# One kernel of attention and a gated scan: gates and sums by readiness, the second half's group norm by token halves

**Trace summary.** The page is one execution under the profiler, slowest core; times in us unless marked ns, Lnnn a source line. Parts: engine busy times, 40 slices in busy tenths (PEclk is TensorE's granted clock), DMA queues, the critical chain, the costliest instruction groups (busy, mean ns, idle before and its releaser), DMA issues.

```text
span 119.1 us, 2574 instructions; the slowest of 8 cores (115.6 to 119.1 us)
## 1 busy us (share of the span) xinstructions
PE 103.3 (87%) x924; PEld 70.2 (59%) x924; DVE 86.4 (73%) x207; ACT 64.6 (54%) x206; POOL 48.3 (41%) x94
## 2 busy tenths in 40 slices
PE   6999979999999999998886988999998397884990
PEld 2355867767747575766544545676867344451880
DVE  0346889787988979697954445975999997368852
ACT  4022688979697959797693071027254005604830
POOL 0000175747375685757474000151988682000000
PEclk9999999999999999999997699999999959999999
DMA  1990999960000000000000000000000000000002
GB/s 49 233 190 24 171 303 298 345 241 0 0 6 0 0 3 6 0 0 6 3 0 0 6 0 0 0 0 0 3 0 0 0 6 0 0 0 0 0 0 88
DMA packets 1980, 5.89 MB, mean 49 GB/s; under 512 B 432, under 2 KB 1584, under 8 KB 1840
## 3 DMA queue, kind: packets, MB, share of 16 engines
q1 hardware_dynamic: 1680, 5.40, 16.1%
q10 hardware_dynamic: 288, 0.33, 1.4%
HBM read 5.47 MB, written 0.26 MB: 48 GB/s over the span
## 4 chain that ended last, share of the span: by engine, by line
PE 51%; DVE 18%; ACT 9%; issue 8%; POOL 6%; DMA 5%; ACTq 0%; DVEq 0%
PE bank L777 13%; PE bank L760 6%; PE bank L1270 5%; POOL probs L400 5%; DMA params_sb<-params_dram 5%; ACT probs L591 4%; PE bank L731 4%; DVE neg_max L466 3%; PE bank L246 3%; PE bank L148 3%; PE bank L1362 2%; DVE xj L1007 2%; DVE pT L497 2%; PE bank L1442 2%; PE bank L707 2%
## 5 line engine op out<-in xcount | busy, mean ns | idle before, releaser
L400 POOL TENSOR_SCALAR probs<-probs,recip 128x256 f32<-128x256 f32 x64 | 29.6, 478 | 21.5 <-DVE recip L472 21.3
L591 ACT ACTIVATE probs<-bank,neg_max 128x256 f32<-128x256 f32 x64 | 29.8, 495 | 4.0 <-DVE neg_max L466 4.0
L731 PE MATMUL bank<-cd,qq 64*128 64x256 f32 x128 | 23.4, 384 | 0.3 <-ACT qq L599 0.2
L466 DVE TENSOR_REDUCE neg_max<-bank 128x2 f32<-128x512 f32 x32 | 21.0, 679 | 2.1 <-PE bank L731 1.2
L777 PE MATMUL bank<-pT,z 128*64 128x256 f32 x128 | 17.7, 415 | 0.4 <-ACT pT L617 0.3
L731 PEld LDWEIGHTS bank<-cd,qq 64*128 64x128 f32 x128 | 16.4, 187 | 1.5 <-ACT qq L599 0.6
L760 PE MATMUL bank<-ident,probs 64*128 64x64 f32 x256 | 13.0, 229 | 4.3 <-POOL probs L400 4.2
L497 DVE COPY pT<-bank 128x512 f32<-128x512 f32 x16 | 11.0, 687 | 7.2 <-PE bank L760 7.0
L760 PEld LDWEIGHTS bank<-ident,probs 64*128 64x128 f32 x256 | 10.7, 138 | 9.0 <-POOL probs L400 4.8
L591 ACT ACTIVATION_READ_ACCUMULATOR probs<-bank,neg_max 128x1 f32 x64 | 14.4, 226 | 0.0
L777 PEld LDWEIGHTS bank<-pT,z 128*64 128x64 f32 x128 | 8.7, 144 | 7.6 <-issue 3.1
(11 more groups left out here) (143 smaller groups left out, 162.1 us busy)
## 6 DMA issues: line engine op xcount, KB each, us to landing
params_sb<-params_dram SPq DMA_DIRECT2D x1, 3888.0 KB, 16.4
cd<-ctx_dram SPq DMA_DIRECT2D x2, 256.0 KB, 7.3
params_sb<-params_dram SPq DMA_DIRECT2D x1, 322.5 KB, 7.6
params_sb<-params_dram ACTq DMA_DIRECT2D x1, 260.0 KB, 5.6
X<-x_dram SPq DMA_DIRECT2D x1, 256.0 KB, 3.6
out_dram<-X SPq DMA_DIRECT2D x2, 128.0 KB, 1.7
params_sb<-params_dram ACTq DMA_DIRECT2D x1, 65.0 KB, 3.4
state_sb<-state_dram SPq DMA_DIRECT2D x1, 32.0 KB, 3.1
```

Source lines behind the costliest of these rows:

```text
L400: nc.gpsimd.tensor_scalar(row, row, recip[:, s, n:n + 1], 1.0, ALU.mult, ALU.mult)\
L466: nc.vector.tensor_reduce(neg_max[:, s, 2 * h:2 * h + 2], shape3(scores(g, h)), mybir.AxisListType.X, ALU.max, negate=True).then_inc(max_r ...
L591: nc.scalar.activation(probs[:, s, h, q, :], scores(g, h)[:, q * C:(q + 1) * C], ACT.Exp, bias=neg_max[:, s, n:n + 1], accum_out=sums[:, s ...
L731: ins = nc.tensor.matmul(scores(g, h)[:, q * C:(q + 1) * C], qq[HALF[h], m, v, q * P:(q + 1) * P], cd[HALF[h], m, :], start=True, stop=True)
```

**Old kernel.**

- median of 3 runs: 121.51 us (121.5, 121.51, 130.5)
- the profiled execution's own time: 120.89 us
- its span, first to last instruction, slowest core (core 5): 119.1 us
- spans of the 8 cores: 115.6 to 119.1 us
- busy: PE, PEld: 103.3 us (87%), 70.2 us (59%)
- busy: DVE, ACT, POOL: 86.4 us (73%), 64.6 us (54%), 48.3 us (41%)
- granted clock of PE, 40 slices, in tenths: 9999999999999999999997699999999959999999

**Computes.**

```
x = x + attention(groupnorm(x), context)           # softmax per row, 8 heads
xa = layernorm(x); sx = shifted(xa) - xa; xj = xa + sx * (maa_j + low rank mix)
w = exp(-exp(...)); r, k, v = projections;  g = silu(xg @ Wg.T)
step:  a = k v^T;  out = r (faaaa * a + s);  s = a + w * s         # over 64 tokens
y = (y - mean_head) * rsqrt(var_head + eps) * gn_w + gn_b
x = x + (y * g) @ Wo.T
xc = layernorm(x);  x = x + sigmoid(xr2 @ fWr.T) * (relu(xk2 @ fWk.T)**2 @ fWv.T)
```

**Modification.**

**Attention.** DVE's `invert_sums(b, 1)` goes ahead of `take_pT(a)`. Of the last unit's last two rows POOL normalises one and DVE the other (`normalise_last`, with a semaphore of its own that `turn` waits for). `low_inputs` is split in two: `low_differences` runs at the end of the turn `a` = 12, `low_sums` between the last two `take_pT`. Statistics, normalising and transposes of the first layer norm each come two units earlier, and the transposes go behind `attend(b)`; ACT's `affine` goes ahead of `take_pT(12)`.

**Scan.** On DVE `own_part(0)` and `ruk(1)` both come after step 4. On PE `project_gate(1)` and `sum_rs(0)` come after step 4, `add_own(0)` and `sum_ruk(1)` after step 5, `variance(0)` and `add_own(1)` after step 6. For c = 0 `sum_rs` now opens the accumulation of `y` and `add_own` closes it.

**Group norm and output.** c = 1 is done in two halves of 128 tokens (`GROUPS`). y is scaled and multiplied with the gate before the inverse deviation is known (`scale`), which leaves one multiplication behind it (`group_norm`). The bias goes its own way: POOL multiplies the gate with it (`gated_bias`), and PE adds that with a product of its own into the same banks. Idle products: the four ahead of the output product go, those ahead of the two transposes become 7 and 5 instead of 5 and 2.

```diff
-            take_pT(a)
-            invert_sums(b, 1)
+            invert_sums(b, 1)
+            if b == UNITS - 1:
+                normalise_last()
+            take_pT(a)
+            if b == UNITS - 1:
+                low_sums(nc, dve, shared, 0)
...
+        def normalise_last():
+            nc.vector.tensor_scalar(probs[:, 1, 1, 1, :], probs[:, 1, 1, 1, :], recip[:, 1, 3:4], None, ALU.mult)\
+                .then_inc(last_normalised, 1)
...
-            if a == UNITS - HP:
+            attend(a)
+            attend(b)
+            if a == UNITS - HP - 2:
                 pe.wait_ge(ride_taken, len(RIDES))
                 norm1.turn(nc, pe, norm_banks, ident, [0])
-            attend(a)
-            attend(b)
...
+        for n, c in enumerate((1, 0)):                                   # POOL, behind its last product with r
+            pool.wait_ge(S["gate_ready"], n + 1)
+            nc.gpsimd.tensor_scalar(gb[:, c, :], g[:, c, :], shared.gn_half[:, 1, c:c + 1], 1.0, ALU.mult, ALU.mult)\
+                .then_inc(S["gated_bias"], 1)
...
-                   1: [lambda: ruk(0)], 2: [lambda: v_low(1)], 3: [lambda: ruk(1)], 4: [lambda: own_part(0)],
+                   1: [lambda: ruk(0)], 2: [lambda: v_low(1)], 4: [lambda: own_part(0), lambda: ruk(1)],
...
+        gate(1)                                                          # DVE
+        gate(0)
+        scale(1)                                                         # yd = y * gn_w/2 * g, behind all squares
+        scale(0)
+        for at in range(len(GROUPS)):
+            group_norm(at)                                               # yd = yd * rstd
...
-                   4: [lambda: sum_ruk(1), lambda: add_own(0)],
-                   5: [lambda: sum_rs(0, range(PAIRS_OF_C)), lambda: project_gate(1)],
-                   6: [lambda: variance(0)],
-                   7: [lambda: add_own(1), lambda: sum_rs(1, range(2)), lambda: sum_rs(1, [2]),
-                       lambda: sum_rs(1, [3])]}
+                   4: [lambda: project_gate(1), lambda: sum_rs(0, range(PAIRS_OF_C))],
+                   5: [lambda: add_own(0), lambda: sum_ruk(1)],
+                   6: [lambda: variance(0), lambda: add_own(1)],
+                   7: [lambda: sum_rs(1, range(2)), lambda: sum_rs(1, [2]), lambda: sum_rs(1, [3])]}
...
         variance(1)
-        shared.keep_clock(nc, banks[2], 4)
-        token_product(output_bank, yd, W["Wo"], S["output_product"], S["gated"])
-        shared.keep_clock(nc, banks[4], 5)
+        variance(2)
+        for n, c in enumerate((1, 0)):
+            pe.wait_ge(S["gated_bias"], n + 1)
+            for b in range(TT):
+                add_output(b, gb, c, start=n == 0)
+        pe.wait_ge(S["gated"], 1)
+        for b in range(TT):
+            add_output(b, yd, 0)
+        for b in range(TT):
+            pe.wait_ge(S["gated"], b + 2)
+            add_output(b, yd, 1, stop=True).then_inc(S["output_product"], 1)
+        shared.keep_clock(nc, banks[4], 7)
         N2.turn(nc, pe, turn2[0], ident, [0])
-        shared.keep_clock(nc, banks[4], 2)
+        shared.keep_clock(nc, banks[4], 5)
         N2.turn(nc, pe, turn2[1], ident, [1])
```

More of the change, by code:

```diff
@@ L223, with low_differences, low_sums @@
 PAIR_SAMPLES = [slice(0, 2), slice(2, 4)]
-def low_inputs(nc, dve, shared, pair):
+def low_differences(nc, dve, shared, pair):
+    for c in range(CT):
+        shared.norm1.diff(nc, dve, c, PAIR_SAMPLES[pair], CT * pair)
+def low_sums(nc, dve, shared, pair):
     N1 = shared.norm1
     samples, done = PAIR_SAMPLES[pair], CT * pair
-    for c in range(CT):
-        N1.diff(nc, dve, c, samples, done)
     for c in range(CT):
@@ L396, in normalise @@
             pool.wait_ge(recip_ready, 2 * g + h + 1)
-            for q in range(QT):
+            for q in range(1 if (g, h) == (UNITS - 1, 1) else QT):
                 n = 2 * h + q
@@ L561, in vector @@
                 invert_sums(b + 2, 0)
-        low_inputs(nc, dve, shared, 0)
+            if m == B - 1 and v == 0:
+                low_differences(nc, dve, shared, 0)
         add_residual(B - 1)
@@ L629, in scalar @@
             m, v = divmod(a, HP)
+            if m == B - 1 and v == 0:
+                act.wait_ge(norm1.turned, CT)
+                norm1.affine(nc, act, norm_banks, shared.par("ln1_w"), shared.par("ln1_b"), PAIR_SAMPLES[0])
             take_pT(a)
@@ L639, in scalar @@
                 exps(b + 2, 1)
-            if m == B - 2 and v == 2:
+            if m == B - 2 and v == 0:
                 norm1.inverse_std(nc, act, shared.eps, 0)
-            if m == B - 1 and v == 0:
-                act.wait_ge(norm1.turned, CT)
-                norm1.affine(nc, act, norm_banks, shared.par("ln1_w"), shared.par("ln1_b"), PAIR_SAMPLES[0])
         norm1.inverse_std(nc, act, shared.eps, 1)
@@ L995, in vector @@
                 .then_inc(N1.affine_done, 1)
-        low_inputs(nc, dve, shared, 1)
+        low_differences(nc, dve, shared, 1)
+        low_sums(nc, dve, shared, 1)
         def add_token(name):
@@ L1098, in vector @@
         last_product_with_r()
[L1099 to L1103, removed]
+        gate(1)
[4 more added lines that the diff above has]
+            group_norm(at)
         def residual(b):
@@ L1233, in scalar, with square, group_rstd @@
         gate_tanh(1)
-        for c in range(CT):
+        def square(at):
+            c, tokens = GROUPS[at]
             act.wait_ge(S["rs_summed"], c + 1)
-            nc.scalar.activation(sq[:, c, :], y[c], ACT.Square).then_inc(S["squared"], 1)
-            if c == 0:
-                act.preload_act_table_set("natural_log_exp_and_others")
-            act.wait_ge(S["group_var"], c + 1)
-            nc.scalar.activation(rstd[:, c, :], var_bank[c], ACT.Ln, bias=shared.eps[:, 0:1])\
-                .then_inc(S["group_log"], 1)
-            act.wait_ge(S["group_log"], c + 1)
-            nc.scalar.activation(rstd[:, c, :], rstd[:, c, :], ACT.Exp, scale=-0.5).then_inc(S["group_rstd"], 1)
+            nc.scalar.activation(sq[:, c, tokens], y[c][:, tokens], ACT.Square).then_inc(S["squared"], 1)
+        def group_rstd(at):
+            c, tokens = GROUPS[at]
+            act.wait_ge(S["group_var"], at + 1)
+            nc.scalar.activation(rstd[:, c, tokens], var_bank_of(at), ACT.Ln, bias=shared.eps[:, 0:1])\
+                .then_inc(S["group_log"], 1)
+            act.wait_ge(S["group_log"], at + 1)
+            nc.scalar.activation(rstd[:, c, tokens], rstd[:, c, tokens], ACT.Exp, scale=-0.5).then_inc(S["group_rstd"], 1)
+        square(0)
+        act.preload_act_table_set("natural_log_exp_and_others")
+        group_rstd(0)
+        square(1)
+        square(2)
+        group_rstd(1)
+        group_rstd(2)
         def affine(b, c):
```

76 lines of the change are left out of this document (42 added, 34 removed).

**Estimate beforehand.** Bounds: three stages of waits (end of attention, scan, `rs_summed` to residual) plus clock falls after PE standstills. Slowest core 117.5 - 2.2 = 115.3, plus 0.3 for a kept fall, plus 1.79 around the span: 117.4 us, range 115.8 to 119.2.

**Outcome.** Faster: a run takes 3.0% less time than it did.

The changed kernel takes 117.69 us (117.1 to 119.1) where the kernel before took 121.50: a ratio of 0.9699, 95% interval 0.9658 to 0.9740. A second measurement, on another chip, gave 0.9774 (0.9657 to 0.9891). The forecast was 117.4, its range 115.8 to 119.2. The total is hit, in part by luck: the order of work gave 1.0 us less than forecast, and the slowest core had fewer falls of the clock than forecast, by about as much.

The account below looks back on a forecast made before the run.

Parts of the forecast that it names:

- End of attention, -0.8: Last attention turn: earlier reciprocal and a row moved to DVE let PE go on sooner; -0.8 us, bounds -1.1 and -0.3.
- Loop, 0 with a bound of +0.3: Attention loop: earlier reciprocals gain nothing because ACT becomes the limit; 0 us, bounds -1.0 and +0.3.
- `ruk(1)`, -0.8: Scan on DVE: moved behind step 4, `ruk(1)` takes 0.5 instead of 1.32 us; -0.8, bounds -0.9 and 0.
- PE's order ahead of `rs_summed`, -0.56: Scan's end: only two of 16 sums remain behind DVE's last product, 0.45 us instead of 1.01; -0.56.
- R to the residual, 0: From `rs_summed` to the residual: PE's 14 instructions replace the shortened chain as limit; 0 us, bounds -1.2 and +0.4.
- Contention, the rival with 0.12: DVE and POOL delay each other at `normalise_last`, `low_differences` and perhaps `ruk(1)`; 118.3 us, chance 0.12.
- Clock: Scan and end of attention: shorter PE waits remove most clock falls, gaining 1.5 us more per fall gone.
- The price of 1.5 each: Cost of one fall of PE's clock: 1.4 us seen in `attend`, 1.5 taken for the scan.
- an early fall and 0.3 for a kept one: Slowest core: core 2 keeps its fall during parameter arrival, 115.3 us; 0.3 added because one core probably keeps a fall.
- windows at 1.00 from 60 us on: Sign in the profile: PE granted its full clock in every window from 60 us on.
- A wait under 0.5: Sign at the end of attention: PE waits under 0.5 us for POOL ahead of the last transposes.
- a residual at 3.9 to 4.0: Sign in the tail: the residual begins 3.9 to 4.0 us after `rs_summed`.

Follow-up runs that it names:

- a4: Changed kernel with the first layer norm's two transposes behind the last scores and `affine` behind `take_pT(12)`: 120.96 us, ratio 0.988 to the kernel before.
- c3: Kernel before with one line of the change, `ruk(1)` behind step 4 of the scan: 120.93 us, one execution.
- b4: Changed kernel with one line undone, `ruk(1)` back behind step 3 of the scan: 121.67 us, one execution.
- a3: Changed kernel with the group norm and the idle products of the kernel before: 120.11 us, no ratio.
- b3: Changed kernel with VectorE adding the bias and doing c = 0 first, and the first norm's transposes behind the last scores: 117.68 us, ratio 0.963.
- b1: Changed kernel, unaltered, measured again on another chip: 119.30 us, ratio 0.977 to the kernel before.
- c1: Kernel before with idle products in PE's waits at the end of attention and in the scan, and 7 and 5 in the tail: 121.80 us, ratio 0.990.
- b2: Kernel before with idle products in PE's waits at the end of attention and in the scan: 121.62 us, ratio 1.000.

**Why the prediction came out right, and where it did not.**

**End of attention, -0.8: the mechanism held, the term was a little too large.** From the transposes of unit 14 (61.33 before, 61.53 after) to the mark it is 7.98 before and 7.38 after, 0.6 less. PE's waits for POOL went from 1.43 to 0.63, where I had said under 0.5, and `attend` takes 2.26 instead of 2.03, since its second unit waits for the copies. With the norm out of the way (a4) stage A is 0.68 shorter.

**Loop, 0 with a bound of +0.3: the bound was the value.** I saw the transposes ahead of `turn(12)` and priced them at nothing. a4 gives 0.3 for them. The transposes at their new place (54.63 to 55.00 on core 7) take 0.37, and exponentials wait behind them: work moved onto that path cost nearly its full length here. Counted from the first product of `attend`, the transposes of unit 14 come at 40.66 (core 0 after) instead of 40.42 (core 7 before), 0.24 later.

**`ruk(1)`, -0.8: right,** 0.94 alone in c3, 0.86 in b4. This was read from two durations of one operation, with and without POOL beside it.

**PE's order ahead of `rs_summed`, -0.56: wrong.** This is the step of the prediction that failed. I had counted, behind DVE's last product, only the two instructions that read it and one pipeline length, 0.45. The critical chain of core 7 shows four behind the others:

```profile
96.13 1.01 PE bank L1408 x12
97.15 1.04 PE bank L1408 x4
98.54 0.71 PE bank L1429 x4
99.25 3.04 PE bank L1468 x14
```

The first two of these four read POOL's own last product, which ends at 96.27 + 0.73 = 97.00, hardly ahead of DVE's at 97.28. So PE reaches the two that read DVE's product late, and 1.04 for four is three steps of 0.22 and a length of 0.38. The twelve ahead of them took no more, 1.08 (96.06 to 97.14), and sixteen took 1.09 before, less than 0.05 a step. As I read it, that pace needs sums that go in turn to different quarters of the rows of `y` (`tile_position` in `sum_rs`), and the last four all go to one quarter; no run varied it. So the sums end 0.89 behind DVE, 1.01 before: PE's new order won 0.1, as c3 against a3 also has it.

**R to the residual, 0: right in kind,** 4.14 against 3.95 worked out and 4.00 before. The last row above shows it: the 14 instructions begin at 99.09 and end at 102.29, which less one length of 0.38 is 13 steps of 0.217. b3 is the other evidence. That this stage costs 0.2 against the old tail lay within my bound of +0.4.

**Contention, the rival with 0.12.** It needed `normalise_last` to be held up beside POOL. It took 0.35 us beside POOL and shows no wait. POOL's three rows took 1.55, 0.52 each, where the four ahead took 0.46 each: 0.17 more, beside DVE's differences and its multiplication. So the rival came in small on POOL's side, a third of the 0.5 that it named. Where VectorE reads two tensors beside POOL the traces have 1.33 against 0.47 (b4, c3). The Trainium skill, "GPSIMD Engine Reference", Specifications, has contention on the shared SBUF interface for VectorE instructions with two SBUF inputs; by that rule, these two traces agree.

**Clock.** The falls of the second half went, as forecast, on all eight cores of the first profile. The price of 1.5 each was about right: cores of the kernel before at a mean clock of 1.00, 0.985, 0.97 and 0.957 (none to three falls) needed 116.7, 117.8, 118.9 and 121.0 us on the chip of b1, as medians. What I missed is which core ends last. I gave the slowest one an early fall and 0.3 for a kept one, span 115.6. The forecast's core would have ended there with the order at 2.2; with the real 1.2 it would have been 116.6. In two of the four executions on the first chip no core fell at all, and the slowest ended at 115.3 and 115.6. Order short by 1.0, falls better by about as much: that is why 117.4 met 117.7, and it is luck.

**How the 3.8 us divide.** Order 1.2, shown by stages A and B. The clock alone gave 1.2 in c1 (0.3 to 2.1), where early falls remained. That leaves 1.4 by the first measurement and 0.4 by b1's ratio (2.8 of 121.5), and with these intervals the rest may be nothing. Early falls are one candidate, since 3 of 32 cores had any fall in the first measurement and 12 of 40 in b1. The standstill inside the first `attend`, at full clock, is another: it cost a core of b1 1.8 us (49.86 against 48.05). No run varied either, so this last share is argued, not shown.

**The signs.** Of those that the prediction named, `ruk(1)` near 0.46, windows at 1.00 from 60 us on and PE without a gap from the means to the idle products came. A wait under 0.5 (0.63), `attend` at 2.0 (2.26), `rs_summed` under 0.5 behind DVE (0.89) and a residual at 3.9 to 4.0 (4.14) did not.

**What to carry to other kernels.**

An operation's duration can hold a wait: compare the same operation at two places before ordering anything around it, since one line gave all of the scan's gain here. When a chain is shortened, count what its successor engine has queued: the new tail cost 0.2, and 1.0 came only when eight instructions left PE (b3, which also reordered VectorE). In a program on eight cores compare stages on cores at full clock first, and ask separately which core ends last.

**What the runs showed of the hardware.**

A fall of the clock has several places. With the waits at 60 to 100 us filled, half of the cores kept their clock where one in nine did, and no time was won (b2); with the tail filled as well 1.0% was (c1). Idle products in a wait cost almost nothing (stage A 0.1 longer, stage B unchanged). Whether a standstill brings a fall differs from core to core: 2.24 us in the scan did so on four of eight cores of the kernel before, 1.29 us (c3) and 1.83 us (b4) on none of eight (waits read on core 7).

One operation of VectorE with two tensors from SBUF took 1.33 us beside GpSimd's product and 0.47 us without it.

The early fall, between 7 and 25 us while parameters arrive, is in all 14 profiles, on one to five of the eight cores, and sets the slowest core of the changed kernel's profile (core 1, 117.3 us). The next slowest, core 3 at 116.3, never fell: it stood still for 1.04 us inside the first 16 products of `attend`. What causes either is open.
